# Straight code instead of loops over the tiles, the first sample loaded during the projections, and the result added at a tile's head

## The edit

Both `Fori` loops become Python loops, so that every tile's instructions are written out. `wh` lives only until the projections end; the first sample gets a room of its own (`room`), which earlier stages use for scratch. Its keys, query, scales, new values and two of four gathered value chunks (`EV = 2`) are loaded after tile 12 of the projections; for this the chunks run in another order, all key chunks first, then the values, then the output weights. The other two value chunks are gathered at the start of attention. In attention VectorE adds the result of an earlier tile ahead of the first maximum of a tile, not behind the first step's work. The turned heads have four buffers, not five, and the squares are stored as bfloat16.

```diff
-        NB, NR, NO = 4, 4, 5
+        NB, NR, NO = 4, 4, 4
-        square = [sb(f"square{i}", [P, HB, HD], F32) for i in range(2)]
+        square = [sb(f"square{i}", [P, HB, HD], BF16) for i in range(2)]
...
         def tiles(engine, body):
-            body(0, 0)
-            body(1, 1)
-            with engine.Fori(2, NT - 3, 2) as t:
-                body(t, 0)
-                body(t + 1, 1)
-            body(NT - 2, 0)
-            body(NT - 1, 1)
+            for t in range(NT):
+                body(t, t % 2)
+        EARLY = 12
+        SPLIT = (2 * NT * CHUNKS // 3 + 2) // 3
...
+        PARTS = NT * CHUNKS // 3
+        def chunk_of(t, c):
+            return divmod(t * CHUNKS + c, PARTS)
...
+            def first_sample():
+                for i in range(NO):
+                    sp.wait_ge(out_q[i], 16 * -(-ROT // NO))
+                sp.wait_ge(v_out, 16 * 4)
+                sp.wait_ge(rs_out, 16)
+                sp.wait_ge(pages_in, 16)
+                for i in range(3):
+                    sp.wait_ge(c_out[i], 16 * SPLIT)
+                load_sample(nc, sp, 0, 0, 0, keys0, query0, rscale0, page0, k_d, kn_d, q_d, rs_d, early)
+                load_fresh(sp, 0, fresh0, vn_d, early)
...
+                    if t == EARLY and n == BLK - 1:
+                        first_sample()
             tiles(sp, body)
             store_chunk(NT - 1, CHUNKS - 1)
             store_scales(NT - 1, 1)
-            sp.wait_ge(blk_done, NT * BLK)
-            sp.dma_start(page_row, pages.rearrange("(o b) j -> o (b j)", o=1)).then_inc(pages_in, 16)
-            for i in range(3):
-                sp.wait_ge(c_out[i], 16 * NT * CHUNKS // 3)
...
-            load_sample(nc, sp, 0, 0, 0, keys0, query0, rscale0, page_row, k_d, kn_d, q_d, rs_d, early)
-            load_fresh(sp, 0, fresh0, vn_d, early)
...
             def first_values():
-                pool.wait_ge(blk_done, NT * BLK)
                 for i in range(3):
-                    pool.wait_ge(c_out[i], 16 * NT * CHUNKS // 3)
-                for c in range(LC):
+                    pool.wait_ge(c_out[i], 16 * SPLIT)
+                for c in range(EV):
...
+                if t == EARLY:
+                    first_values()
...
         def groups(engine, body):
             body(0, 0, 0)
             body(1, 1, 1)
-            with engine.Fori(2, NT - 1, 2) as t:
-                body(t, 0, 2)
-                body(t + 1, 1, 2)
+            for t in range(2, NT):
+                body(t, t % 2, 2)
...
+            for c in range(EV, LC):
+                g.indirect_dma_start(out=values[0][c][:, :, :].rearrange("p h two d -> p (h two d)"), out_offset=None, in_=v_d,
+                                     in_offset=bass.IndirectOffsetOnAxis(v_idx[:, c:c + 1].bitcast(U32), 0)
+                                     ).then_inc(rest_in, 16)
...
+                if isinstance(n, int) and n == 0:
+                    pe.wait_ge(rest_in, 16 * (LC - EV))
...
             def body(t, p, past):
                 for i in range(U):
                     n = t * U + i
+                    if i == 0 and past == 2:
+                        result(t - 2, p)
                     maximum(t, i)
...
-                    if i == 0 and past == 2:
-                        result(t - 2, p)
```

More of the change, by code:

```diff
@@ L62 @@
 SCAN = 2
+EV = 2
 def after(eng, sem, value):
@@ L142, in conditional_residual, with taker, take @@
         lens_f = keep("lens_f", [P, B], F32)
[L144 to L161, removed]
+        ROOM = (NPP + 1) * HK * 2 * PS + HK * 2 * P + EV * HK * 2 * HD + HK * HD + 2 * NPP
+        room = keep("room", [P, ROOM], F16)
+        rscale0 = keep("rscale0", [P, HK], F32)
+        def taker():
+            taken = [0]
+            def take(shape, dt):
+                n = 1
+                for extent in shape:
+                    n *= extent
+                n *= 2 if dt in (F32, I32) else 1
+                part = room[:, taken[0]:taken[0] + n]
+                taken[0] += n
+                assert taken[0] <= ROOM
+                part = part if dt == F16 else part.bitcast(dt)
+                names = "abcd"[:len(shape)]
+                sizes = dict(zip(names, shape))
+                return part.rearrange(f"p ({' '.join(names)}) -> p {' '.join(names)}", **sizes)
+            return take
+        take = taker()
         keys0 = take([NPP + 1, HK, 2, PS], F16)
         query0 = take([HK, 2, P], F16)
-        values0 = take([LC, HK, 2, HD], F16)
+        values0 = [take([HK, 2, HD], F16) for _ in range(EV)]
         fresh0 = take([HK, HD], BF16)
[L167 to L171, removed]
+        page0 = take([NPP], I32)[0:1]
+        first = (keys0, query0, values0, fresh0, rscale0, page0)
         ab = ExitStack()
@@ L183, in conditional_residual @@
             wb = mid("wb", [P, 2, HD], F32)
+            wh = mid("wh", [P, KD, NW], F16)
             wl = mid("wl", [P, KD, NW], F16)
@@ L196, in conditional_residual @@
                          mixer, bias, iota8, lin, route, low, xa, per_row, lens, mixers, lin_t, route_t, b_t, w_t, x_v, q_norm,
-                         k_norm, inv_freq)
+                         k_norm, inv_freq, taker())
                 mixing(nc, ident, mag, pow2, up, down, cs, vw, oscale, wa, wb, wh, wl, blocks, mixer, bias, iota8,
-                       lin, route, low, xa, x_v, w_t, wo_t, k_t, v_rows, x3_d)
+                       lin, route, low, xa, x_v, w_t, wo_t, k_t, v_rows, x3_d, taker())
             projections(nc, ident, ident16, up, cs, vw, cos, sin, wa, wb, wh, wl, first, v_idx, pages, wo_t, k_t,
                         v_rows, x3_d, q_d, rs_d, kn_d, vn_d, k_d, v_d, wo_d)
-        attention(nc, ident, ident16, oscale, v_idx, lens_f, first, norm, k_d, v_d, kn_d, vn_d, q_d, rs_d, wo_d, x3_d, out_v)
+        attention(nc, ident, ident16, oscale, v_idx, lens_f, first, k_d, v_d, kn_d, vn_d, q_d, rs_d, wo_d, x3_d, out_v, pages)
 def prologue(nc, ident, ident16, mag, pow2, up, down, v_idx, lens_f, place, freq, cos, sin, wa, blocks, mixer, bias,
-             iota8, lin, route, low, xa, per_row, lens, mixers, lin_t, route_t, b_t, w_t, x_v, q_norm, k_norm, inv_freq):
+             iota8, lin, route, low, xa, per_row, lens, mixers, lin_t, route_t, b_t, w_t, x_v, q_norm, k_norm, inv_freq,
+             take):
     ctx = ExitStack()
@@ L232, in prologue @@
         iota_i = sb("iota_i", [P, E], I32)
-        angle, fold, turns = (sb(name, [P, NT, HALF], F32) for name in ("angle", "fold", "turns"))
+        angle, fold, turns = (take([NT, HALF], F32) for _ in range(3))
         loaded = [sem(f"loaded{i}") for i in range(NBUF)]
@@ L390, in mixing @@
 def mixing(nc, ident, mag, pow2, up, down, cs, vw, oscale, wa, wb, wh, wl, blocks, mixer, bias, iota8, lin,
-           route, low, xa, x_v, w_t, wo_t, k_t, v_rows, x3_d):
+           route, low, xa, x_v, w_t, wo_t, k_t, v_rows, x3_d, take):
     ctx = ExitStack()
@@ L415, in mixing @@
         hgt = [sb(f"hgt{j}", [P, P], F32) for j in range(TI)]
-        wraw = [sb(f"wraw{i}", [P, 1, WC], F32) for i in range(3)]
-        ring = [sb(f"ring{i}", [P, CH], F32) for i in range(2)]
+        wraw = [take([1, WC], F32) for i in range(3)]
+        ring = [take([CH], F32) for i in range(2)]
         found = sb("found", [P, 3, SCAN * NG], F32)
@@ L742, in projections @@
         XHIGH = 5
-        keys0, query0, values0, fresh0, rscale0, page_row = first
+        keys0, query0, values0, fresh0, rscale0, page0 = first
         pages_in, early, early_values = sem("pages_in"), sem("first_sample"), sem("first_values")
@@ L750, in projections, with store_of, head_views @@
         c_high, c_low = sem("chunk_high"), sem("chunk_low")
-        def head_views(n):
+        def store_of(t, n):
+            count, at = divmod(t * ROT + n, NO)
+            return at, count
+        def head_views(t, n):
+            buf = turned[store_of(t, n)[0]]
             if n < QB:
                 src = tq[n % 2][:, :].rearrange("p (h b s) -> p b h s", h=HB, b=BT)
-                dst = turned[n % NO][:, :].rearrange("p (b two h s) -> p b two h s", b=BT, two=2, h=HB)
+                dst = buf[:, :].rearrange("p (b two h s) -> p b two h s", b=BT, two=2, h=HB)
                 return src, dst[:, :, 0], dst[:, :, 1]
             src = tq[n % 2][:, :].rearrange("p (h b s) -> p b h s", h=HB, b=BT)
-            dst = turned[n % NO][:, :].rearrange("p (b h two s) -> p b h two s", b=BT, two=2, h=HB)
+            dst = buf[:, :].rearrange("p (b h two s) -> p b h two s", b=BT, two=2, h=HB)
             return src, dst[:, :, :, 0], dst[:, :, :, 1]
@@ L784, in projections, with chunk_views @@
                  wo_d.rearrange("p (c n) h m -> c p n (h m)", n=2))
+        PARTS = NT * CHUNKS // 3
+        def chunk_of(t, c):
+            return divmod(t * CHUNKS + c, PARTS)
         def chunk(i, t, c):
-            kind, half = divmod(c, 2)
+            kind, at = chunk_of(t, c)
             n = halves if kind == 0 else 1
```

(67 more changed lines are left out.)

## The computation

```python
x = x + cond(x, W0[c]); x = x + lora(x); x = x + cond(x, W2[c])
q = rope(rmsnorm(x @ Wq.T)); k = rope(rmsnorm(x @ Wk.T)); v = x @ Wv.T   # 32 heads of q, 8 of k and v, 128 wide
k_all = concat(k_cache[block_table], k)      # 16 pages of 32 positions, and the 32 new ones
v_all = concat(v_cache[block_table], v)
scores = q @ k_all.T / sqrt(128), masked beyond cache_seqlens
x = x + (softmax(scores) @ v_all) @ Wo.T
```

## Where the time went without the edit

| what | before |
|---|---|
| median of three runs | 2297.32 us |
| the profiled execution: time, span | 2293.93 us, 2292.3 us |
| TensorE (PE) busy | 2093.6 us, 91% |
| VectorE (DVE), ScalarE (ACT), GpSimd (POOL) busy | 74%, 64%, 48% |
| mean granted TensorE clock | 0.972 |
| DMA | 522.83 MB, mean 228 GB/s |

### One profiled run, no edit

How to read it: one execution, slowest core, us unless ns; L and a number is a source line. 1 busy time by engine, 2 the same in 40 slices (tenths; PEclk the granted TensorE clock), 3 DMA queues, 4 the chain that set the end, 5 groups by cost and what they waited for, 6 DMA issues and landing times.

```text
span 2292.3 us, 62299 instructions
## 1 busy us (share of the span) xinstructions
PE 2093.6 (91%) x17328; PEld 1365.6 (60%) x17328; DVE 1687.3 (74%) x4445; ACT 1476.6 (64%) x4201; POOL 1095.0 (48%) x1841
## 2 busy tenths in 40 slices
PE   0886999999999958999989999998998998998999
PEld 0443555555555536677767766776776776776775
DVE  7787677777777747777767777776776776776774
ACT  0453667777776746677766766675776776775774
POOL 3343455555556534445444454544444454544442
PEclk9997999999999979999999999999999999999999
DMA  7885465655556579888886887887887887887882
GB/s 281 313 297 201 134 212 171 202 183 192 193 192 206 180 265 323 258 250 251 246 246 207 251 247 214 241 252 212 243 252 214 256 245 219 253 244 215 249 245 68
DMA packets 402162, 522.83 MB, mean 228 GB/s; under 512 B 50865, under 2 KB 297521, under 8 KB 399794
## 3 DMA queue, kind: packets, MB, share of 16 engines
q1 hardware_dynamic: 361010, 371.71, 51.9%
q0 software_dynamic: 40832, 147.34, 19.7%
HBM read 426.36 MB, written 92.54 MB: 226 GB/s over the span
## 4 chain that ended last, share of the span: by engine, by line
PE 52%; issue 4%; SPq 4%; DMA 2%; DVE 1%; POOL 0%; ACT 0%; DVEq 0%; POOLq 0%; ACTq 0%
PE att_scores L1470 13%; PE att_y L1516 13%; PE att_tr L1479 9%; PE att_o L1504 4%; PE att_o L1505 4%; PE att_o L1506 4%; SPq L101 2%; PE att_o L1507 1%; PE att_tr_new L1485 1%; PE att_scores L1471 1%; SPq L95 1%; DMA wh<-k_parts 1%; DMA att_values<-v_parts,att_idx 1%; DVE att_res L1644 0%; DVE att_prob L1615 0%
## 5 line engine op out<-in xcount | busy, mean ns | idle before, releaser
L1615 DVE CUSTOM_DVE_ANT_0 att_prob<-att_scores,att_mask 128x544 f32<-128x544 f32 x512 | 370.7, 724 | 327.6 <-PE att_scores L1471 273.2
L1547 ACT ACTIVATE att_tph<-att_tr 128x512 f16<-128x512 f32 x512 | 306.5, 599 | 369.3 <-PE att_tr L1479 354.6
L1416 POOL CAST att_parts<-wh 128x96 f16<-128x96 f32 x512 | 135.6, 265 | 624.9 <-DVE wh L1632 422.5
L1516 PE MATMUL att_y<-att_wo,att_ot 128*128 128x512 f16 x1536 | 409.3, 380 | 8.7 <-DVE att_res L1644 8.7
L1639 DVE TENSOR_TENSOR att_tpl<-att_tr,att_tph 128x512 f16<-128x512 f32 x512 | 349.8, 683 | 1.1 <-ACT att_tph L1547 0.7
L1479 PE MATMUL att_tr<-ident,wh 128*128 128x128 f32 x2048 | 330.7, 285 | 0.0
L1088 POOL TENSOR_TENSOR proj_rn<-proj_ra,proj_rb 128x512 f32<-128x512 f32 x128 | 189.5, 1481 | 234.9 <-DVE proj_rb L1213 234.9
L964 PE MATMUL proj_blk<-wh,proj_xt 128*128 128x512 f16 x768 | 292.3, 381 | 0.8 <-DVE proj_xt L1169 0.8
L965 PE MATMUL proj_blk<-wl,proj_xt 128*128 128x512 f16 x768 | 292.3, 381 | 0.0
L966 PE MATMUL proj_blk<-wh,proj_xt 128*128 128x512 f16 x768 | 292.1, 380 | 0.0
L1470 PE MATMUL att_scores<-wh 128*128 128x512 f16 x768 | 228.2, 387 | 60.5 <-issue 29.1
(11 more groups left out here) (195 smaller groups left out, 5133.7 us busy)
## 6 DMA issues: line engine op xcount, KB each, us to landing
wh<-k_parts SPq DMA_DIRECT2D x512, 128.0 KB
att_keys<-k_parts SPq DMA_DIRECT2D x512, 128.0 KB
q_parts<-proj_turned SPq DMA_DIRECT2D x128, 256.0 KB, 3.0
v_new_parts<-proj_vp SPq DMA_DIRECT2D x64, 256.0 KB, 3.1
wh<-q_parts SPq DMA_DIRECT2D x32, 512.0 KB
att_query<-q_parts SPq DMA_DIRECT2D x32, 512.0 KB
pro_ring<-in_w_t SPq DMA_DIRECT2D x12, 1024.0 KB
mix_wraw<-in_w_t POOLq DMA_DIRECT2D x24, 512.0 KB, 5.7
```

The costliest lines, as they stand in the source:

```text
L1516: last = mm(y_ps[:, :], ot[p][:, a, h, :], wo[:, h, w, :], start=(h == 0 and start), stop=(h == HQ - 1 and stop))
L1547: copy = lambda out, in_, **kw: nc.scalar.activation(out, in_, ACT.Copy, **kw)
L1615: v.tensor_tensor_reduce(out=prob[q][:, :], in0=sc[q], in1=mask[bi % 2][:, at:at + LK], scale=1.0, scalar=-3.0e38, op0=ALU.add, op1=ALU.ma ...
```

## On the chip

The edit saved 2.6% of the run time.

The changed kernel takes 2238.49 us, the median of four runs (2234.99 to 2244.02), against 2296.76 us (2294.26 to 2305.46). The ratio is 0.9742, 95% interval 0.9709 to 0.9775: 58.3 us less. The forecast was 2229 us, between 2200 and 2252.

A forecast was written before the change was run, and what follows sets the result against it. Attention was taken to be bounded by TensorE, except at back edges, handoff and result. Back edges 51, handoff 13, result 5 and projections 2 less 3 gave 68 us saved, so 2229 us, between 2200 and 2252.

The forecast's parts named there:

- The step on the back edges: Attention loop: six back edges stop TensorE and lower its clock, 8.5 us each; straight code removes nearly all, about 51 us.
- The way to the other side: Attention: straight code halts for instructions in each of 14 unrolled tiles at 9 us, about 2355 us; slower 0.03.
- The handoff: Change of blocks: loading the first sample at tile 12 shortens TensorE's 20.2 us wait, 13 us saved.
- The projections: Projections' loop: 2 us saved by straight code, 3 us lost to SyncE's sample loads amid head stores, with four buffers.
- The result at the tile's head: Attention: adding the result ahead of the maximum cuts att_y's 8.0 us of waits in 12 pieces, 5 us saved.

## Review

### Why the prediction came true, and which terms of it were off

**The main cause.** The attention loop jumped back six times, and at each jump TensorE, VectorE and GpSimd stopped with nothing in the profile to wait for (up to 5.7, 5.2 and 9.1 us), and ScalarE stood idle behind TensorE; written out straight, the loop has no such stops. The kernel before with its attention alone written out straight, and nothing else changed, took 2246.75 us instead of 2296.76 in the comparison of the change and 2297.02 in its own: 50.3 of the 58.3 us that the whole change brought. The changed kernel with the attention loops put back took 2284.61 instead of 2238.49 us, 46.1 more. With a loop of six tiles, which jumps once, one stop of 5.4 us came back, and 6.9 us with it. This loop cost by its back edges; between them its steps are as fast as straight code (a sample of eight steps took 21.0 us in either, and only a tile's head took 0.25 us longer in the loop).

**The step on the back edges: right, and right in size.** The prediction counted the matmuls missing around three edges, took 8.5 us for each of six, and said 51 us. By the masks that open the samples, the sample pairs at the six edges took 309.9 us in the kernel before, and a pair at a head without an edge 42.86: 52.7 us. The whole stretch that had been the loop took 55.3 us less when attention alone was written out straight. Counting missing instructions in a stretch holds what the list of waits does not. The six waits of TensorE sum to only 29.1 us; the rest is TensorE at its lower clock (the 16 us around the first edge were granted a mean of 0.61) and engines that wait for each other until the chain is full again. At the first edge of the kernel before (TensorE, then VectorE; idle time ahead of the instruction in brackets):

```profile
1194.32 0.61 PE L1470 MATMUL att_scores<-wh 128*128 128x512 f16 x1 [4.35 <-issue]
...
1194.78 0.48 DVE L1601 TENSOR_SCALAR att_mask<-att_iota,lens_f 128x512 f32<-128x512 f16 x1 [5.18 <-issue]
```

That the engines stop to get instructions is a reading of "issue", not a row: what the runs show is that the stops come with the jumps and go with them. The Trainium skill, on the page "Runtime: NRT & Kernel Launch", section "Instruction fetch mechanics", says that a taken branch to a target outside the instruction memory's window has to fetch the target before execution goes on; the trace agrees as far as it shows, with these 4.35 us idle on TensorE and 5.18 us on VectorE. The page "Advanced Engine Details and Errata" of the Trainium skill, section "Control Flow Timing", gives a compare-and-branch about 108 ns; the stop on TensorE at this edge is some forty times that, so it is far more than the branch itself.

**The way to the other side: did not come.** It was that straight code would halt once in every unrolled tile. After, from 1000 us on, TensorE has no wait on "issue", and VectorE and ScalarE have none over 0.2 us. GpSimd's waits ahead of the new tokens' weights are put down to "issue" for 493 us, and before for 136 us and to VectorE's weights for 416; their sum fell, and none is over 2.4 us where before had 9.1. Straight code did not fetch more either: the two instruction queues moved 3.5 MB after and 3.8 MB before.

**The handoff: right mechanism, too large.** Predicted were 13 us for loading the first sample during the projections. From the last tile's x to the first mask the time fell from 64.06 to 57.12 us, 6.9 us, and in the other runs with the early load it was 57.1 and 57.6. The load itself is worth more: put back to the end of the projections in the changed kernel, it makes the handoff 67.9 us, 10.8 longer. But the change also puts two gathers ahead of the position table on GpSimd, from which the first mask is made: VectorE waits 2.9 us for that table, with the early load and with the late one, where before it waited not at all, and TensorE waits 4.2 us for the first maximum (1.3 us at most before). That the next samples' transfers take some of the gain back, as the prediction expected, isn't shown: the masks of the first eight samples took 2.1 us longer than before, but 2.5 us longer with the load put back late, and 3.0 us longer in the kernel before with straight attention, which has no early load.

**The projections: the loss was put too small, and this term was mis-sized most.** Predicted were 2 us saved by straight code and 3 us lost by the load in their midst, 1 us in sum. They took 7.4 us longer (561.2 us against 553.8; other executions of the same code took 558.7 and 565.1 after, 556.9 before). Nothing was saved that shows: two undisturbed tiles took 73.8 us in either form, so these loops' back edges had cost nothing that could be seen. Tile 13, into which the load falls, took 41.5 us, and 37.5 us with the load put back late: 4.0 us, by the way that the prediction named: SyncE busy with the load for 16 us, a store of turned heads issued late, a buffer not free. A further 3.1 us went in tile 4 (40.0 us instead of 36.9), also with the load late (40.1 us there). That tile was undisturbed (37.5 us) in the run with the attention loops put back, whose projections are the same code, and the kernel before with straight attention lost as much in its tile 2, in projections that are still a loop. In each of these tiles TensorE's wait for the keys that ScalarE scales (0.9 us in tile 4 before) was 2.2 to 2.5 us long, and after it the granted clock was lower. The ten us from 380 us in the changed kernel, then in the run with the attention loops put back, where the wait was 1.4 us:

```profile
380.00:390.00 10.00, 7.78 (x33) 3.77 (x33) 5.38 (x14) 6.66 (x28) 2.63 (x3) 0.83 0.06 18
```

```profile
380.00:390.00 10.00, 8.58 (x47) 4.51 (x45) 6.89 (x18) 8.11 (x38) 4.46 (x4) 1.00 0.17 54
```

What lengthens that wait in one tile of some executions stays open; it isn't tied to the straight code by these runs.

**The result at the tile's head: right.** Predicted were 5 us. A pair of samples at a head without an edge fell from 42.86 to 42.38 us, 0.48 us for each of 14 tiles, 6.7 us; against the kernel before with straight attention (42.76 us a pair, 1167.87 us from sample 8 to sample 63, then 1162.67) it is 5.2 us. The waits for the result (8.0 us) went away, and 2.3 us of waits for the maximum behind it came.

**The sum.** The prediction added 51 us for the edges, 13 for the handoff and 5 for the result, less 1 in the projections, to 68 us and 2229 us. The medians fell by 58.3 us to 2238.49 us, the spans of the two profiled executions by 57.0. In those spans the handoff brought 6.1 us less than counted and the projections cost 6.4 us more; 2.1 us in the first eight samples and 1.0 us ahead of the projections were lost that no term had. The loop's stretch, edges and result together, gave 4.5 us more (60.5 where 56 were counted). The main term was right by its mechanism and nearly in size; the load of the first sample was not: it gave 4 to 6 us net (by the profiled executions and by the medians of the run with the late load) where 10 were counted.

### What to carry to other kernels

Where a kernel is bounded by one busy engine, look at a loop's back edges: count instructions missing in the stretch around an edge, not the waits alone, multiply by the number of edges, and write the body out if that is more than noise (the projections' loop in this kernel cost nothing that shows). A loop with fewer, longer passes already takes most of it: with one jump in place of six attention's loop cost 13 us more than straight code, not 46. When a load is moved into another stage, look at who issues it there: the queue that is blocked by its issues may hold stores on which buffers wait, and the time that was won at the end is partly paid in the middle.

### What the runs showed of the hardware that I had not expected

An edge's price was not the same in two forms of this loop, and the likely reason, not tested alone, is what stands at the loop's head. In the kernel before VectorE stopped twice at an edge, for 5.2 us before the mask and 4.1 us again before the first maximum; with the result moved to the head and the loops put back it stopped once (30.9 us in six stops, and 0.6 us in all before the maximum), and an edge cost 6.9 us instead of 8.8. And the same kind of loop, in the projections, showed no cost at its edges: the pairs of tiles took the same 73.8 us with it and without it where no tile was disturbed, and no stop of TensorE on "issue" stands in that stage.
